# Products of a zeroed tile on TensorE in the first image, zeroing of pT on GpSimd, and new program orders in a vision transformer block

**Profiler page.** How to read it: one execution, slowest core, us unless ns; L and a number is a source line. 1 busy time by engine, 2 the same in 40 slices (tenths; PEclk the granted TensorE clock), 3 DMA queues, 4 the chain that set the end, 5 groups by cost and what they waited for, 6 DMA issues and landing times.

```text
span 753.7 us, 25054 instructions; the slowest of 8 cores (752.1 to 753.7 us)
## 1 busy us (share of the span) xinstructions
PE 694.4 (92%) x9720; PEld 587.6 (78%) x9720; DVE 570.3 (76%) x1644; ACT 550.4 (73%) x1621; POOL 417.4 (55%) x544
## 2 busy tenths in 40 slices
...
## 3 DMA queue, kind: packets, MB, share of 16 engines
...
## 4 chain that ended last, share of the span: by engine, by line
PE 76%; ACT 9%; DVE 6%; POOL 5%; issue 3%; DMA 1%; SPq 0%; POOLq 0%; ACTq 0%; DVEq 0%
PE banks L686 73%; ACT p L1032 3%; ACT parts L988 2%; ACT xn L988 2%; PE banks L723 2%; POOL qkb L663 2%; POOL qkn L658 1%; POOL parts L619 1%; POOL rstd L603 1%; ACT qkc L1044 1%; DMA ident<-in_ident 1%; POOL oT L677 1%; DVE pT L1188 1%; PE banks L861 0%; DVE nmax L1239 0%
## 5 line engine op out<-in xcount | busy, mean ns | idle before, releaser
L1032 ACT ACTIVATE p<-banks,nmax 99x197 f32<-99x197 f32 x384 | 157.0, 434 | 2.3 <-DVE nmax L1239 2.2
L658 POOL TENSOR_TENSOR qkn<-qkn,ln_b 128x396 f32<-128x396 f32 x96 | 88.8, 939 | 94.7 <-DVE qkn L1332 94.7
L686 PE MATMUL banks<-qkb 64*99 64x197 f16 x2304 | 128.9, 249 | 2.8 <-POOL qkb L663 2.2
L1239 DVE TENSOR_REDUCE nmax<-banks 99x4 f32<-99x788 f32 x96 | 92.1, 976 | 41.3 <-PE banks L686 41.3
L686 PEld LDWEIGHTS banks<-qkb 64*99 64x99 f16 x2304 | 106.6, 123 | 12.3 <-issue 5.3
L663 POOL TENSOR_TENSOR qkb<-qkn,qkb 128x396 f16<-128x396 f32 x96 | 89.8, 945 | 10.2 <-ACT qkb L1052 10.0
L686 PE MATMUL banks<-x2T,wqkc 128*128 128x198 f16 (+1 forms) x960 | 92.8, 251 | 1.9 <-DVE x2T L1275 1.1
L1338 DVE TENSOR_REDUCE nmax<-banks 99x4 f32<-99x788 f32 x96 | 89.3, 971 | 0.8 <-PE banks L686 0.6
L686 PEld LDWEIGHTS banks<-x2T,wqkc 128*128 128x128 f16 (+1 forms) x960 | 82.0, 98 | 6.9 <-issue 1.3
L1032 ACT ACTIVATION_READ_ACCUMULATOR p<-banks,nmax 99x1 f32 x384 | 83.1, 217 | 0.0
L652 POOL TENSOR_TENSOR sq<-qkc 128x396 f32<-128x396 f32 x96 | 78.6, 847 | 5.2 <-ACT qkc L1044 5.2
(11 more groups left out here) (159 smaller groups left out, 1439.1 us busy)
## 6 DMA issues: line engine op xcount, KB each, us to landing
...
```

The costliest lines, as they stand in the source:

```text
L658: nc.gpsimd.tensor_tensor(normed, normed, ln_b[:].unsqueeze(2).to_broadcast([128, 2, TP]), op=ALU.add).then_inc(s_qkb.up(), 1)
L686: return nc.tensor.matmul(o, l, r, start=first, stop=last)
L1032: last = nc.scalar.activation(p1[0:TC, h, c, :], o[0:TC, j, c * T:c * T + T], ACT.Exp, bias=nmax1[:, c, h:h + 1], accum_out=sum1[:, c, h:h ...
L1239: V.tensor_reduce(nmax1[:, :, 2 * n:2 * n + 2].rearrange("p c h -> p h c"), pair(img, "s1", n)[0:TC, :, 0:2 * T].rearrange("p h (c q) -> p ...
```

**Timings so far.**

| what | value |
|---|---|
| time, median of 3 runs | 756.04 us (755.83 to 757.22) |
| profiled execution, time and span | 755.51 us, 753.7 us |
| TensorE products busy | 694.4 us (92%) |
| VectorE, ScalarE, GpSimd busy | 570.3 (76%), 550.4 (73%), 417.4 us (55%) |
| TensorE in the chain that ended last | 76% |
| waits of TensorE in 0 to 110 us, the two longest | 11.3 us for the split of x1 by GpSimd, 9.9 us for proj_tok |
| waits of TensorE in 112 to 700 us | 2.2 us in all |
| span of the 8 cores | 752.1 to 753.7 us |

**Reference program.**

```python
def reference(x, ...):                      # x: 128 x 3 x 224 x 224, fp32
    p = patches_16x16(x)                    # 196 patches, 3 channels
    f = rfft2(p, norm="ortho").real * freq_h * freq_w
    h = concat(cls, f.flat @ proj_w.T + proj_b) + pos_emb      # 197 tokens x 192
    n = layernorm(h)                        # layer 1: 12 heads of 16
    q, k, v = n @ Wq + bq, n @ Wk + bk, n @ Wv + bv
    h = h + softmax(q @ k.T / 4) @ v @ Wo + bo
    n = layernorm(h)                        # layer 2: 12 heads of 64
    q, k, v = split(n @ qkv_w + qkv_b)
    q, k = layernorm(q) * wq + bq, layernorm(k) * wk + bk
    o = softmax(q @ k.T / 8) @ v
    gates = shared_softmaxes(n), top2_of_10(softmax(n @ wg))   # one factor per head
    return h + (gates * o).flat @ proj_w + proj_b
```

**Modification.** TensorE gets products of a zeroed fp16 tile `idle_x`, 128 x 128 by 128 x 198: 46 ahead of the basis products, and in image 0 alone 10, 24, 6, 10 and 8 ahead of the waits of `tok`, `x1T`, the first `qk1`, the first `s1` and the first `ctx`. Each writes a bank that the phase after it starts anew. The zeroing of rows 96 to 127 of `pT` goes from VectorE to GpSimd, as a fourth `prep` piece. VectorE's first `prep` piece now stands ahead of the fold of image 0, and the others at new places, as do ScalarE's. The orders of all images are new on all four engines; the numbers of phases are the same, and TensorE's order now repeats, with its banks, every two images instead of every image.

```diff
-VALUES_READY, OUTPUT_READY = 1, 2
+VALUES_READY, OUTPUT_READY, PADDED2 = 1, 2, 3
+IDLE_FIRST = 46
+IDLE_BEFORE = {"tok": 10, "x1T": 24, "qk1": 6, "s1": 10, "ctx": 8}
 ORDER = {
     "pe": """
-tok@0 x1T@7 qk1@0 s1@67 s1@45 qk1@3 v1@2 tok@1 s1@67 qk1@0 s1@34 s1@12 s1@56 x1T@0 ctx@7 qk1@0 ctx@4 ctx@3 s1@56 s1@12 qk1@0
-wo@7 v1@4 tok@3 s1@56 qk1@7 x2T@0 qk@7 qk@6 s1@45 qk@7 qk@6 qk@3 qk@7 s1@01 s1@56 x1T@2 ms@7 ms ms ctx@4 rstd@7 rstd@3 qk1@2
+tok@0 x1T@1 qk1@0 qk1@7 qk1@6 s1@45 s1@23 v1@1 tok@0 s1@67 s1@45 x1T@0 s1@12 s1@67 ctx@3 qk1@0 qk1@4 ctx@5 ctx@1 qk1@2 s1@67
+s1@34 wo@5 v1@0 tok@1 s1@67 x2T@5 s1@67 qk@0 qk@1 qk@0 x1T@7 qk@6 qk@5 qk@6 s1@01 s1@23 ms@7 ms ms ctx@4 qk1@5 rstd@6 rstd@7
...
     "dve": """
-fold tok prep prep prep x1T prep prep prep qk1 prep fold s1 s1 qk1 tok s1 qk1 s1 ctx s1 s1 x1T ctx ctx qk1 cl cl fold cl s1
+prep fold prep prep tok prep prep prep x1T fold prep qk1 qk1 s1 s1 qk1 tok s1 s1 ctx ctx x1T s1 s1 fold ctx qk1 cl qk1 cl cl
...
     "act": """
-prep nx1 x1T prep qk1 prep prep prep qk1 prep s1 s1 v1 qk1 s1 nx1 s1 x1T s1 s1 ctx qk1 ctx ctx qk1 s1 s1 v1 nx2 qk1 s1 x2T
+prep prep nx1 prep x1T prep qk1 prep qk1 prep qk1 s1 s1 v1 s1 nx1 s1 x1T s1 s1 qk1 ctx qk1 ctx ctx qk1 s1 s1 v1 nx2 s1 x2T
...
     "pool": """
-root1 nx1l h1b prep root1 prep nx1l prep h1b root2 nx2l root1 sq sq nx1l sq sq sq sq h2b bias bias bl bias bias h1b root2 bl
+root1 nx1l prep h1b prep root1 nx1l prep prep h1b root2 nx2l root1 h2b nx1l sq sq sq sq sq sq bias bias bl bl bias bias bias
...
+        idle_x = sb("idle_x", [128, TP], F16)
...
+                if n == 3:
+                    pool.wait_ge(s_const, QK_READY)
+                    nc.gpsimd.memset(pT[96:128], 0.0).then_inc(s_values, 1)
+                    pool.wait_ge(s_values, PADDED2)
...
+            def idle_products(o, count):
+
+                for _ in range(count):
+                    mm(o[:, 0:TP], idle_x[:, 0:128], idle_x[:])
+
+            pe.wait_ge(s_idle, 1)
+            idle_products(banks[:, 7, :], IDLE_FIRST)
             pe.wait_ge(s_pw, 1)
...
                 wait_room(pe, img, "tok", 0)
+                if img == 0:
+                    idle_products(o, IDLE_BEFORE["tok"])
                 pe.wait_ge(*s_fold.at(img, 1))
...
                 wait_room(pe, img, "x1T", 0)
+                if img == 0:
+                    idle_products(psum(img, "x1T", 0), IDLE_BEFORE["x1T"])
                 pe.wait_ge(*s_x[0].at(img, 1))
...
                 if img == 0:
                     act.wait_ge(s_const, ROWS_READY)
+                    act.wait_ge(s_values, PADDED2)
...
+            V.memset(idle_x[:], 0.0).then_inc(s_idle, 1)
             V.memset(xs[:], 0.0)
...
-                    V.memset(pT[96:128], 0.0)
```

More of the change, by code:

```diff
@@ L159 @@
[L159 to L197, removed]
@@ L198 @@
-st@23 st@01 st@67 st@45 st@23 gT@0 sm@1 sm sm o2@7 o2@6 gb@7 gb@5 o2@4 gb@3 proj@0
+tok@0 x1T@1 qk1@0 qk1@7 qk1@6 s1@45 s1@23 v1@1 tok@0 s1@67 s1@45 x1T@0 s1@12 s1@67 ctx@3 qk1@0 qk1@4 ctx@5 ctx@1 qk1@2 s1@67
+s1@34 wo@5 v1@0 tok@1 s1@67 x2T@5 s1@67 qk@0 qk@1 qk@0 x1T@7 qk@6 qk@5 qk@6 s1@01 s1@23 ms@7 ms ms ctx@4 qk1@5 rstd@6 rstd@7
+qk1@0 rstd@1 rstd@6 ctx@2 ctx@3 rstd@7 v2@1 qk1@6 s1@45 s1@23 v2@7 wo@0 v1@1 tok@7 v2@6 rstd@7 s2@45 s2@23 s1@01 s2@67 s2@45
+v2@2 x2T@3 s1@01 s2@67 s2@45 qk@3 qk@2 qk@6 x1T@7 qk@4 nmT@5 qk@0 qk@6 st@45 st@23 st@01 st@45 st@23 st@01 s1@67 s1@45 ms@2
@@ new lines @@
+ms ms ctx@3 sm@0 sm sm qk1@1 gT@2 rstd@6 o2@7 o2@4 rstd@0 qk1@2 rstd@7 gb@6 gb@0 rstd@5 o2@4 ctx@7 ctx@6 gb@4 rstd@0 v2@1
+qk1@5 s1@23 s1@67 v2@4 wo@0 v1@1 tok@4 v2@0 rstd@7 s2@56 s2@34 s1@12 proj@0 s2@56 s2@34 v2@7 x2T@2 s1@01 s2@56 s2@34 qk@7
+qk@2 qk@5 x1T@6 qk@3 nmT@4 qk@7 qk@5 st@01 st@23 st@45 st@01 st@23 st@45 s1@67 s1@01 ms@2 ms ms ctx@3 sm@4 sm sm qk1@5 gT@2
+rstd@6 o2@7 o2@6 rstd@7 qk1@4 rstd@6 gb@0 gb@7 rstd@1 o2@2 ctx@6 ctx@0 gb@7 rstd@5 v2@2 qk1@1 s1@34 s1@67 v2@0 wo@5 v1@2
+tok@0 v2@1 rstd@0 s2@67 s2@45 s1@23 proj@1 s2@67 s2@45 v2@0 x2T@3 s1@12 s2@67 s2@45 qk@0 qk@3 qk@6 x1T@7 qk@4 nmT@5 qk@0
@@ new lines @@
+qk@6 st@45 st@23 st@01 st@45 st@23 st@01 s1@67 s1@45 ms@2 ms ms ctx@3 sm@0 sm sm qk1@1 gT@2 rstd@6 o2@7 o2@4 rstd@0 qk1@2
+rstd@7 gb@6 gb@0 rstd@5 o2@4 ctx@7 ctx@6 gb@4 rstd@0 v2@1 qk1@5 s1@23 s1@67 v2@4 wo@0 v1@1 tok@4 v2@0 rstd@7 s2@56 s2@34
+s1@12 proj@0 s2@56 s2@34 v2@7 x2T@2 s1@01 s2@56 s2@34 qk@7 qk@2 qk@5 x1T@6 qk@3 nmT@4 qk@7 qk@5 st@01 st@23 st@45 st@01
+st@23 st@45 s1@67 s1@01 ms@2 ms ms ctx@3 sm@4 sm sm qk1@5 gT@2 rstd@6 o2@7 o2@6 rstd@7 qk1@4 rstd@6 gb@0 gb@7 rstd@1 o2@2
+ctx@6 ctx@0 gb@7 rstd@5 v2@2 qk1@1 s1@34 s1@67 v2@0 wo@5 v1@2 tok@0 v2@1 rstd@0 s2@67 s2@45 s1@23 proj@1 s2@67 s2@45 v2@0
@@ new lines @@
+x2T@3 s1@12 s2@67 s2@45 qk@0 qk@3 qk@6 x1T@7 qk@4 nmT@5 qk@0 qk@6 st@45 st@23 st@01 st@45 st@23 st@01 s1@67 s1@45 ms@2 ms ms
+ctx@3 sm@0 sm sm qk1@1 gT@2 rstd@6 o2@7 o2@4 rstd@0 qk1@2 rstd@7 gb@6 gb@0 rstd@5 o2@4 ctx@7 ctx@6 gb@4 rstd@0 v2@1 qk1@5
+s1@23 s1@67 v2@4 wo@0 v1@1 tok@4 v2@0 rstd@7 s2@56 s2@34 s1@12 proj@0 s2@56 s2@34 v2@7 x2T@2 s1@01 s2@56 s2@34 qk@7 qk@2
+qk@5 x1T@6 qk@3 nmT@4 qk@7 qk@5 st@01 st@23 st@45 st@01 st@23 st@45 s1@67 s1@01 ms@2 ms ms ctx@3 sm@4 sm sm qk1@5 gT@2
+rstd@6 o2@7 o2@6 rstd@7 qk1@4 rstd@6 gb@0 gb@7 rstd@1 o2@2 ctx@6 ctx@0 gb@7 rstd@5 v2@2 qk1@1 s1@34 s1@67 v2@0 wo@5 v1@2
@@ new lines @@
+st@23 st@45 s1@67 s1@01 ms@2 ms ms ctx@3 sm@4 sm sm qk1@5 gT@2 rstd@6 o2@7 o2@6 rstd@7 qk1@4 rstd@6 gb@0 gb@7 rstd@1 o2@2
+ctx@6 ctx@0 gb@7 rstd@5 v2@2 qk1@1 s1@34 s1@67 v2@0 wo@5 v1@2 tok@0 v2@1 rstd@0 s2@67 s2@45 s1@23 proj@1 s2@67 s2@45 v2@0
+x2T@3 s1@12 s2@67 s2@45 qk@0 qk@3 qk@6 x1T@7 qk@4 nmT@5 qk@0 qk@6 st@45 st@23 st@01 st@45 st@23 st@01 s1@67 s1@45 ms@2 ms ms
+ctx@3 sm@0 sm sm qk1@1 gT@2 rstd@6 o2@7 o2@4 rstd@0 qk1@2 rstd@7 gb@6 gb@0 rstd@5 o2@4 ctx@7 ctx@6 gb@4 rstd@0 v2@1 qk1@5
+s1@23 s1@67 v2@4 wo@0 v1@1 v2@4 rstd@5 s2@23 s2@67 s1@01 proj@4 s2@23 s2@56 v2@7 x2T@4 s1@01 s2@23 s2@56 qk@7 qk@4 qk@2 qk@3
@@ new lines @@
+nmT@0 qk@1 qk@7 st@56 st@34 st@12 st@56 st@34 st@01 s1@56 s1@23 ms@7 ms ms ctx@4 sm@0 sm sm gT@1 rstd@7 o2@5 o2@6 rstd@7
+rstd@5 gb@3 gb@2 rstd@6 o2@0 ctx@1 ctx@7 gb@5 rstd@3 v2@2 v2@6 wo@7 v2@0 rstd@1 s2@23 s2@45 proj@0 s2@67 s2@12 v2@3 x2T@0
+s2@12 s2@67 qk@0 qk@5 qk@4 qk@3 nmT@2 qk@1 qk@0 st@67 st@45 st@23 st@01 st@67 st@45 ms@3 ms ms sm@2 sm sm gT@0 rstd@1 o2@7
+o2@1 rstd@0 rstd@7 gb@6 gb@5 rstd@4 o2@3 gb@2 rstd@1 v2@0 v2@7 v2@6 rstd@5 s2@34 s2@12 proj@0 s2@67 s2@45 v2@3 s2@67 s2@12
+nmT@0 st@67 st@45 st@23 st@01 st@67 st@45 sm@3 sm sm gT@2 o2@0 o2@1 gb@0 gb@7 o2@6 gb@7 proj@0
@@ L199 @@
 """,
     "dve": """
-fold tok prep prep prep x1T prep prep prep qk1 prep fold s1 s1 qk1 tok s1 qk1 s1 ctx s1 s1 x1T ctx ctx qk1 cl cl fold cl s1
-s1 qk1 wo tok s1 qk1 x2T s1 ctx s1 s1 x1T ctx var ctx rstd rstd rstd qk1 cl cl fold cl s1 rstd s1 qk1 wo tok s1 rstd rstd
-qk1 s2 x2T s2 s2 s2 s1 s2 s2 nm nmT gl gate ctx gate gate s1 s1 x1T ctx gs var ctx rstd rstd on rstd qk1 on cl cl fold cl on
-s1 rstd s1 qk1 wo tok s1 rstd rstd qk1 s2 x2T proj s2 s2 s2 s1 s2 s2 nm nmT gl gate ctx gate gate s1 s1 x1T ctx gs var ctx
@@ L205 @@
[L205 to L209, removed]
@@ L210 @@
-gate ctx gate gate s1 s1 x1T ctx gs var ctx rstd rstd on rstd qk1 on cl cl fold cl on s1 rstd s1 qk1 wo tok s1 rstd rstd qk1
-s2 x2T proj s2 s2 s2 s1 s2 s2 nm nmT gl gate ctx gate gate s1 s1 x1T ctx gs var ctx rstd rstd on rstd qk1 on cl cl fold cl
-on s1 rstd s1 qk1 wo tok s1 rstd rstd qk1 s2 x2T proj s2 s2 s2 s1 s2 s2 nm nmT gl gate ctx gate gate s1 s1 x1T ctx gs var
-ctx rstd rstd on rstd qk1 on cl cl fold cl on s1 rstd s1 qk1 wo tok s1 rstd rstd qk1 s2 x2T proj s2 s2 s2 s1 s2 s2 nm nmT gl
-gate ctx gate gate s1 s1 x1T ctx gs var ctx rstd rstd on rstd qk1 on cl cl fold cl on s1 rstd s1 qk1 wo tok s1 rstd rstd qk1
@@ L215 @@
-s2 x2T proj s2 s2 s2 s1 s2 s2 nm nmT gl gate ctx gate gate s1 s1 x1T ctx gs var ctx rstd rstd on rstd qk1 on cl cl fold cl
-on s1 rstd s1 qk1 wo tok s1 rstd rstd qk1 s2 x2T proj s2 s2 s2 s1 s2 s2 nm nmT gl gate ctx gate gate s1 s1 x1T ctx gs var
-ctx rstd rstd on rstd qk1 on cl cl fold cl on s1 rstd s1 qk1 wo tok s1 rstd rstd qk1 s2 x2T proj s2 s2 s2 s1 s2 s2 nm nmT gl
-gate ctx gate gate s1 s1 x1T ctx gs var ctx rstd rstd on rstd qk1 on cl cl fold cl on s1 rstd s1 qk1 wo tok s1 rstd rstd qk1
-s2 x2T proj s2 s2 s2 s1 s2 s2 nm nmT gl gate ctx gate gate s1 s1 x1T ctx gs var ctx rstd rstd on rstd qk1 on cl cl cl on s1
@@ L220 @@
-rstd s1 qk1 wo s1 rstd rstd qk1 s2 x2T proj s2 s2 s2 s1 s2 s2 nm nmT gl gate ctx gate gate s1 s1 ctx gs var ctx rstd rstd on
-rstd on cl cl cl on rstd wo rstd rstd s2 x2T proj s2 s2 s2 s2 s2 nm nmT gl gate gate gate gs var rstd rstd on rstd on on
-rstd rstd rstd s2 proj s2 s2 s2 s2 s2 nm nmT gl gate gate gate gs on on on proj
+prep fold prep prep tok prep prep prep x1T fold prep qk1 qk1 s1 s1 qk1 tok s1 s1 ctx ctx x1T s1 s1 fold ctx qk1 cl qk1 cl cl
+s1 s1 qk1 wo tok s1 x2T s1 ctx ctx x1T s1 s1 fold var rstd rstd rstd ctx qk1 rstd cl qk1 cl cl rstd s1 s1 qk1 wo tok rstd s1
@@ new lines @@
```

(14 more changed lines are left out.)

80 lines of the change are left out of this document (43 added, 37 removed).

**Estimate beforehand.** TensorE was taken to set the steady-state time, with gains only before 105 us, where it waits and runs cold: 756 - 5.5 - 2.7 - 5 + 1 = 743.8, stated as 743.5 us, range 733 to 753.

**After the run.** Slower: a run takes 1.5% more time than it did.

The changed kernel takes 767.9 us (767.07 to 768.3) against 756.2 us before: ratio 1.0151, 95% interval 1.0133 to 1.0169, so 11.7 us slower. The profiled execution took 768.02 us, its span is 766.1 us (core 5, the slowest).

What follows compares the result with a forecast made beforehand.

Steps and rivals of the forecast that it cites:

- nothing can be won in the steady state: Steady state: TensorE is busy 43.89 of 44 us per image and the diff drops no products, so no gain there.
- The way to the other side: New per-image orders on four engines: TensorE waits 1 us in some 14 images, 14 us against 12 won; slower: 0.10.
- Basis products warmed by the 46 products of the zeroed tile: Start, while proj_tok loads: the 24 basis products run at the high clock, 24 x 0.16 = 3.8 us won.
- The fold: Image 0: VectorE's first preparation piece now precedes it, moving it from 19 to about 22.6 us, eating the 3.8 us.
- VectorE's first score reduction near 45 us and ScalarE's first exp near 50.5 us: Layer 1 of image 0: without VectorE's zeroing and with preparation moved earlier, about 5.5 us come off the path.
- Image 1's token products warm: Behind the fold: these products start earlier and may run at the high clock, 2.7 us won.
- The sum of the start: Before 105 us: 5.5, 2.7 and 5 us won, 1 us taken back by idle products; called a win of 12.
- TensorE's other cold pieces and short waits: Up to 105 us: other low-clock pieces and short waits of TensorE give perhaps 5 us more.

**Why the prediction was wrong.**

The prediction was 743.5 us (733 to 753), faster at 0.87; the kernel took 767.9 us. The main cause of the measured outcome is a collision between VectorE and GpSimd that the new program orders bring into every image. VectorE scales layer 1's values by the reciprocal row sums (`vs`, 192 small multiplications whose two inputs both lie in SBUF). In the new orders they run while GpSimd squares q and k or subtracts their high parts, all from SBUF, and their mean went from 250 to 583 ns: 132 of them overlap with a reading GpSimd instruction and take 750 ns, the other 60 take 214. TensorE waited 10.5 us for the gated outputs (`on`) and 5.3 us for a copy of row maxima (`nmT`), two instructions that stand right behind four `vs` each in VectorE's order, and an image took 42.71 us instead of 41.41. The new TensorE order has a share in the first wait: it gives the third `ctx` group, the products that use `vs`, a PSUM bank that `on` has to free, and they started 54 ns after `on` and 530 ns after `vs`. With `vs` written in half as many instructions, orders and work otherwise unchanged, the kernel took 751.7 us. With GpSimd's squares and subtractions replaced by writes that read nothing (they are left out in this run, and it speeds GpSimd up as well), `vs` had a mean of 228 ns and the kernel took 742.7 us. With the orders of before put back and the rest of the change kept, it took 751.8 us.

The Trainium skill, "SBUF — State Buffer", section "Who interferes with whom", states this as a rule: "A DVE instruction with two SBUF inputs contends with a GpSimd instruction that reads SBUF, not with one that only writes it". The runs agree with both halves of it: 750 ns for the multiplications beside an instruction that reads, 220 ns for those beside one that only writes. The median of all 192 multiplications was 872 ns, close to the 846 ns that one square takes on GpSimd.

Point by point:

- **That nothing can be won in the steady state, since TensorE is busy 43.89 of 44 us and its products stay the same.** Nothing was won there, but the step that failed is what was made of it: the sum has no term for the steady state, so the likeliest case let it lose nothing either, and it lost 15.7 us over twelve images. The orders of the three other engines were not compared with the old ones by what runs beside what. The orders in the diff had it: six squares in one row on GpSimd, and two groups of `vs` at the same place of VectorE's order; in the kernel before, GpSimd's squares stood in rows of two and four, and four of the multiplications beside an idle GpSimd took 0.63 us, not 2.0 to 2.6.
- **The way to the other side, a wait of 1 us in each of 14 images, ending at 758 us.** This is what happened, at a chance of 0.10. It was 1.3 us per image, 15.7 us over twelve images, and the last stretch was 6.0 us longer. With `vs` in half as many instructions that last stretch is 147.2 instead of 150.4 us, so 3.2 of the 6.0 us are the same collisions.
- **Basis products warmed by the 46 products of the zeroed tile, 3.8 us.** They took 6.98 instead of 8.00 us. The 46 products ended at 6.6 us and TensorE then waited 3.3 us for the scaled projection; the granted clock was 0.60 in 10 to 15 us and 0.50 in 15 to 20. By core it varies: 5.90 to 7.94 us on the eight cores, 8.00 on all of them before, and 4.14 us, all at the high clock, on three cores of the run with `vs` in half as many instructions.
- **The fold (the sum of halves ahead of image 0's token products) moves from 19 to about 22.6 us and eats that win.** It started at 22.87 us.
- **VectorE's first score reduction near 45 us and ScalarE's first exp near 50.5 us, 5.5 us off the path.** Measured 47.09 and 50.31 us, 5.7 us earlier at the exp.
- **Image 1's token products warm, 2.7 us.** They took 2.77 instead of 5.44 us. But with all products of the zeroed tile left out they took 2.77 us too, on all eight cores, so the new order is enough for that. It is not the only way: with the orders of before and all these products in place they took 5.27 us on the slowest core and 2.95 to 3.49 us on the other seven, against 4.69 to 5.44 us before. Without these products the kernel took 1 to 1.5 us more, with overlapping intervals, so what they are worth in the new orders was not resolved.
- **The sum of the start, about 12 us.** The token products of image 3 came 9.3 us earlier on the cores compared; by the medians of the eight cores it is 10.5 us. Up to the first exp the start was sized right; behind it the gain was 3.6 us where the sum had 6.7 (2.7 and 5, less 1). The mis-sized term is the 5 us for TensorE's other cold pieces and short waits: it came short on these cores, where the granted clock was still 0.77, 0.89, 0.79 and 0.69 in the four windows of 10 us from 50 to 90 us.

Three things stay open. With GpSimd's memsets an image took 41.05 us, less than the 41.41 of before; that run halved the time of those GpSimd instructions as well, and which of the two gives the last 0.4 us was not tried apart. And the last stretch of the run with merged `vs` is still 2.8 us longer than before; whether that is what remains of the collisions or the new order of the last images is not known (with GpSimd's memsets, in the same order, it is 142.3 us, 2 us shorter than before). And how much of the 10.5 us a bank for the third `ctx` group that does not wait for `on` would have given back was not tried; by the times in the trace an estimate is up to 0.5 us per image.
